# Full attention of a fused two-layer kernel: float32r row tiles for the scores, 1024-key maxima, and weighted sums in runs of eight matmuls

## The chip, the cores and the metric

The kernel runs on one core of one Trainium2 chip. The metric is the time of the whole kernel in microseconds (us) on the device, the median of three runs. Engines are named as in the profile: PE is TensorE (PEld its weight loads), DVE is VectorE, ACT is ScalarE, POOL is GpSimd, SP is SyncE, which issues the DMAs of the attention stages.

## The reference, cut to what matters

The network is a causal mean, a mixture of experts, an attention, the same experts again, and a second layer of the same kind. The change is in the first attention, over T = 2048 tokens of width 128 with 16 heads of width 8:

```python
qkv = x @ W_qkv + b_qkv                      # q, k, v: (tokens, 16 heads, 8)
energy = einsum('bqhe,bkhe->bqhk', q, k)     # every query against all 2048 keys
attn = softmax(energy, axis=-1) / sqrt(E)
out = einsum('bihv,bvhd->bihd', attn, v)
return out.reshape(B, N, E) @ W_out + b_out
```

All of it is float32, and the softmax takes off the maximum of each row.

## The kernel before

The network runs stage by stage, one after the other, each in blocks that all engines enter and leave together. Stages that the text speaks of:

- `project_heads` (L842) makes q, k and v. It writes q and k, each split into three bf16 parts, to DRAM (`parts_scratch`, six DMAs of 512 KB), and waits until they have landed.
- `attend` (L1078) is the attention itself, with `FullHead` as the shape. It is also used with `WindowHead` for the second layer's windowed attention; that use isn't changed.
- `project_out` follows, then `moe` (layernorm, `route`, `experts`), then `attention_wide`, which has its own code (L1644 to L1696) and already works in float32r.

Within `attend`, a head needs the contraction of 8 values in float32 quality. So q and k of a head are stacked as 72 rows of bf16 (three parts of q against three of k, 8 rows each), with 3 more rows of q that hold minus the row maximum in three parts, against ones in k. One matmul of 72 or 75 rows then gives 128 x 512 scores. A head has:

- 64 **max units**: a matmul of queries against 512 keys (`take_max`, L1175) into one of three PSUM banks, and a DVE reduction of 512 columns (L1282).
- 64 **score units**: a matmul of one key tile against 512 queries (`scores`, L1188) into one of three other banks, and an ACT exponential (L1268) into `p`.
- 16 **groups** of weighted sums (`weigh`, L1201): four float32 matmuls, each 128 keys x 32 columns (the values and a column of ones), side by side in four column tiles of the array. Each float32 matmul shows as two instructions.

The order is written out by hand in `step` of each engine. PE works in order: after each score unit of head t it computes a max unit of head t+1, and after every fourth unit a group. The maxima of a head are therefore ready before its scores start; they are negated on DVE (four or five short operations), turned by PE (L1213), copied (L1309), and put into the three rows of `qs` by a DMA that SP issues (L1122, `put_neg`). Stacked rows for the next head come by six DMAs of 96 KB (L1115, L1117). The finished sums of a head are copied by ACT (L1260), turned by PE (L1220) and divided on DVE (L1314, L1316). Heads 0 to 2 and 12 to 15 are written out; heads 3 to 11 run in a loop of three rounds with three heads each.

The waits that matter here are, for score unit v of head t and for its neighbour on ACT:

```python
if not (t.is_at(0) and v < BANKS):
    pe.wait_ge(exp_ready, t.j * V + (v + 1 - BANKS))
```

so unit v needs the exponential of unit v - 3: two exponentials may still be under way or waiting when PE starts.

Of the kernel before, what the change touches and what calls it, by code (L numbers as in the profile page):

```python
# [14 lines left out]
F32 = mybir.dt.float32  # L15
F32R = mybir.dt.float32r
# [8 lines left out]
P = 128  # L25
# [119 lines left out]
def tile_statistics(nc, m, tiles):  # L145


    for i in tiles:
        nc.vector.bn_stats(m.bn[:, i, :], m.x[:, i, :])  # L149
# [776 lines left out]
            sp.wait_ge(parts_stored, 6 * 16)  # L926


class FullHead:

    MAX_UNITS = NT * (T // BANK)
    EXP_UNITS = NT * (T // BANK)
    PV_GROUPS = NT
    P_RING, P_COLS = 4, T
    MASKED = False

    LATE_AT, COPY_AT, TURN_AT, NEG_AT = 2, 3, 8, 58
    EARLY, MAX_OVER = 8, 53

    @staticmethod
    def max_unit(u):
        return u // 4, slice(u % 4 * BANK, (u % 4 + 1) * BANK), None

    @staticmethod
    def exp_unit(v):
        cols = slice(v % 4 * BANK, (v % 4 + 1) * BANK)  # L950
        return v // 4, cols, None, cols, v // 4 % 4

    @staticmethod
    def groups_after(v):
        return max((v - 2) // 4, 0)

    @staticmethod
    def exps_before(g):
        return 4 * g + 4

    @staticmethod
    def groups_before(v):
        return v // 4 - 3

    @staticmethod
    def group(g):
        return [(q, slice(0, BANK), g, g % 4, slice(q * BANK, (q + 1) * BANK), g == 0, g == NT - 1) for q in range(4)]

    @staticmethod
    def out_tiles(attn):  # L970
        return attn.rearrange("p (g c) d -> p c g d", c=4)


class WindowHead:


# [368 lines left out]
def project_out(nc, m, name, w):  # L1345

    bank_ready = m.sem(f"{name}_turned")
    bank_copied = m.sem(f"{name}_turned_copied")
    y_ready = m.sem(f"{name}_y_ready")
    y_added = m.sem(f"{name}_y_added")  # L1350
    with nc.Block() as block:

        @block.tensor
        def _(pe):
            for b in range(NT // 4 + 1):
                if b < NT // 4:
# [12 lines left out]
        def _(act):  # L1369
            for b in range(NT // 4):  # L1370
                act.wait_ge(bank_ready, b + 1)
                nc.scalar.mul(m.xnT[:, b * BANK:(b + 1) * BANK], m.ps[:, b, :], w.out_scale).then_inc(bank_copied, 1)

        @block.vector
        def _(dve):
            for b in range(NT // 4):
                dve.wait_ge(y_ready, b + 1)
                tiles = m.x[:, 4 * b:4 * b + 4, :]
                nc.vector.tensor_tensor(tiles, m.ps[:, 4 + b, :].rearrange("p (c d) -> p c d", d=D), tiles,
                                        ALU.add).then_inc(y_added, 1)  # L1380
                dve.wait_ge(y_added, b + 1)
                tile_statistics(nc, m, range(4 * b, 4 * b + 4))


WIDE_HEADS = 2
# [430 lines left out]
def expert_weights(nc, m, A, layer, ctx, loads_before):  # L1816
# [29 lines left out]
    if layer == 0:  # L1846
# [2 lines left out]
        w.transfers += [(m.w3[:, c], A["L0_ffn_W3"].rearrange("e (c p) d -> c p e d", p=P)[c]) for c in range(FC)]  # L1849
        w.transfers += [(b1, everywhere(A["L0_ffn_b1"])), (b2, everywhere(A["L0_ffn_b2"])),  # L1850
                        (b3, everywhere(A["L0_ffn_b3"]))]
    else:
        w.shared = Named()
        w.shared.up, w.shared.down = m.w2[:, 0, :], m.w2[:, 1, :].rearrange("p (c d) -> p c d", c=FC)
# [51 lines left out]
def memory(nc, ctx):  # L1906
# [52 lines left out]
    m.cos = sb("cos", [P, NT, ROT])  # L1959
    m.sin = sb("sin", [P, NT, ROT])  # L1960
    m.parts_dram = nc.dram_tensor("parts_scratch", (2, 3, D, T), BF16, kind="Internal").ap()
    m.xn_dram = nc.dram_tensor("xn_scratch", (T, D), F32, kind="Internal").ap()
    m.y_dram = nc.dram_tensor("y_scratch", (K * T + SLOT_TILES * P, D), F32, kind="Internal").ap()
    return m
# [75 lines left out]
```

## Time and profile before

| what | value |
|---|---|
| median of three runs | 2408.39 us (2401.84 to 2412.22) |
| span of the profiled execution | 2406.3 us, first to last instruction |
| what lies around the span | 2.1 us against the median of the runs |
| mean granted clock of TensorE | 0.892 |
| busy share of the span | PE 83%, DVE 61%, ACT 45%, POOL 24% |
| the attention that is changed (`attend`) | from 287.1 us to 1109 us of the span |

A granted clock of 1.00 is 2.4 GHz and 0.50 is 1.2 GHz; a value between is a mean over a stretch with both. PE's busy time counts each matmul from its start to its modelled end, and neighbours overlap, so the starts of consecutive matmuls say more of its pace than the durations.

### The profile page before, as it was taken

The page shows a single profiled execution, that of the slowest core. Times are in us where ns is not written, and L with a number is a line of the kernel's source. Part 1 is how long each engine was busy: PE and PEld are TensorE (multiplying, and loading weights), DVE is VectorE, ACT ScalarE, POOL GpSimd, SP SyncE. Part 2 cuts the span into 40 slices and gives each one's busy share as a digit, 9 for nine tenths or more (in the row PEclk, how much of TensorE's full clock was granted, in tenths as well). Part 3 has the DMA queues.
Part 4 walks back from the last instruction along what each step waited for, and adds up shares of the span by engine and source line. Part 5 has one row for each costly group of instructions (what it writes and reads, how often), then busy time and mean ns, then how long its engine had stood idle before and what let it go on. Part 6 is the DMA issues. An engine that isn't in the chain of part 4 may idle for free. (4 is left out here: it accounts for less than half of the span.)

```text
span 2406.3 us, 41291 instructions
## 1 busy us (share of the span) xinstructions
PE 1988.3 (83%) x11510; PEld 973.6 (40%) x11511; DVE 1464.2 (61%) x3129; ACT 1086.5 (45%) x2059; POOL 575.8 (24%) x624
## 2 busy tenths in 40 slices
PE   3598399999999999996796499997794588888794
PEld 3354113233222232323454455545563255555562
DVE  4665488888788888853666654433443555554433
ACT  1233417777677677774233323333233344445332
POOL 1454100000000000000554246662473100000464
PEclk8799659999899999998798699998997688888997
DMA  7012200000000000000012000004012200000012
GB/s 240 22 36 51 80 16 11 11 15 18 12 11 12 19 13 11 11 1 18 25 36 60 1 1 1 1 1 141 22 46 54 83 32 35 36 31 19 22 44 73
DMA packets 62484, 82.73 MB, mean 34 GB/s; under 512 B 10211, under 2 KB 47715, under 8 KB 61795
## 3 DMA queue, kind: packets, MB, share of 16 engines
q1 hardware_dynamic: 52322, 60.07, 7.7%
q0 software_dynamic: 9984, 20.47, 3.3%
q8 instruction: 91, 1.49, 0.3%
q14 instruction: 87, 0.70, 0.1%
HBM read 58.28 MB, written 21.76 MB: 33 GB/s over the span
## 5 line engine op out<-in xcount | busy, mean ns | idle before, releaser
L1282 DVE TENSOR_REDUCE full_part_max<-ps 128x1 f32<-128x512 f32 x1024 | 635.7, 682 | 105.4 <-PE ps L1175 104.4
L1268 ACT ACTIVATE full_p<-ps 128x512 f32<-128x512 f32 x1024 | 539.3, 601 | 273.0 <-PE ps L1188 270.3
L1175 PE MATMUL ps<-full_ks,full_qs 72*128 72x512 bf16 x1024 | 405.7, 404 | 23.8 <-DMA full_ks<-ones_bf 23.8
L1188 PE MATMUL ps<-full_qs,full_ks 75*128 75x512 bf16 x1024 | 387.2, 388 | 9.9 <-issue 5.5
L1201 PE MATMUL ps<-full_p,full_vh 128*32 128x512 f32 x2048 | 277.8, 615 | 0.8 <-ACT full_p L1268 0.7
L1188 PEld LDWEIGHTS ps<-full_qs,full_ks 75*128 75x128 bf16 x1024 | 98.2, 98 | 318.8 <-ACT full_p L1268 234.7
L1268 ACT ACTIVATE window_p<-ps 128x384 f32<-128x384 f32 (+1 forms) x256 | 117.8, 480 | 171.5 <-PE ps L1166 167.8
L1282 DVE TENSOR_REDUCE window_top<-ps 128x1 f32<-128x384 f32 (+1 forms) x256 | 132.5, 538 | 75.0 <-PE ps L1166 74.2
L1175 PEld LDWEIGHTS ps<-full_ks,full_qs 72*128 72x128 bf16 x1024 | 101.3, 99 | 186.6 <-DVE full_part_max L1282 92.6
L1146 POOL COPY full_vh<-xn 128x128 f32 (+1 forms) x16 | 4.6, 295 | 683.5 <-PE ps L1201 683.5
L1640 POOL TENSOR_TENSOR wide_total<-wide_total,wide_p 128x512 f32<-128x512 f32 x112 | 143.1, 1278 | 72.0 <-ACT wide_p L1738 66.3
L1166 PE MATMUL ps<-far,ident_bf 128*128 128x256 bf16 (+1 forms) x512 | 151.4, 298 | 0.0
L1738 ACT ACTIVATE wide_p<-ps 128x512 f32<-128x512 f32 x128 | 76.6, 599 | 160.5 <-PE ps L1663 158.3
L208 PE MATMUL ps<-ident,xn 128*128 128x128 f32 x128 | 29.6, 420 | 144.0 <-DVE xn L183 144.0
L1750 DVE TENSOR_REDUCE wide_part_max<-ps 128x1 f32<-128x512 f32 x128 | 84.8, 688 | 101.1 <-PE ps L1651 101.1
L1175 PE MATMUL ps<-window_ks,window_qs 72*128 72x384 bf16 (+1 forms) x256 | 94.2, 369 | 58.7 <-DMA window_ks<-parts_scratch 33.7
L1188 PE MATMUL ps<-window_qs,window_ks 75*128 75x384 bf16 (+1 forms) x256 | 91.8, 361 | 0.6 <-DMA window_qs<-window_neg_row 0.4
L208 PEld LDWEIGHTS ps<-ident,xn 128*128 128x128 f32 x128 | 24.4, 210 | 147.2 <-DVE xn L183 145.0
L706 DVE TENSOR_TENSOR moe0a_experts_h<-ps,L_b 128x512 f32<-128x512 f32 x78 | 53.9, 691 | 39.5 <-PE ps L662 18.6
L706 DVE TENSOR_TENSOR moe0b_experts_h<-ps,L_b 128x512 f32<-128x512 f32 x78 | 53.9, 691 | 39.5 <-PE ps L662 18.4
L1201 PEld LDWEIGHTS ps<-full_p,full_vh 128*32 128x32 f32 x2048 | 40.5, 108 | 85.7 <-ACT full_p L1268 67.8
L1650 PE MATMUL ps<-wide_k_high,wide_q 128*128 128x512 f32 x128 | 68.6, 536 | 2.4 <-POOL wide_three L1629 2.4
(544 smaller groups left out, 3302.3 us busy)
## 6 DMA issues: line engine op xcount, KB each, us to landing
full_qs<-parts_scratch SPq DMA_DIRECT2D x48, 96.0 KB
full_ks<-parts_scratch SPq DMA_DIRECT2D x48, 96.0 KB
window_qs<-parts_scratch SPq DMA_DIRECT2D x48, 96.0 KB
window_ks<-parts_scratch SPq DMA_DIRECT2D x48, 96.0 KB
L_w<-in_L_ffn_W SPq DMA_DIRECT2D x2, 2048.0 KB, 11.4
L_b<-in_L_ffn_b SPq DMA_DIRECT2D x2, 2048.0 KB, 11.9
xn_scratch<-xn SPq DMA_DIRECT2D x16, 256.0 KB, 2.6
parts_scratch<-full_in_parts SPq DMA_DIRECT2D x6, 512.0 KB, 3.7
```

The source lines that it names most:

```text
L208: last = nc.tensor.transpose(m.ps[:, i // 4, (i % 4) * P:(i % 4 + 1) * P], m.xn[:, i, :], m.ident[:])
L706: nc.vector.tensor_tensor(out[:, t.s % 2, :], ps, bias(e), ALU.add).then_inc(biased, 1)
L1166: return nc.tensor.matmul(sides, m.ident_bf[:], far, start=False, stop=True)
L1175: last = nc.tensor.matmul(bank, qs[t.s][0:ROWS, qt * P:(qt + 1) * P], ks[t.s][0:ROWS, keys], start=True, stop=not head.MASKED)
L1188: last = nc.tensor.matmul(bank, ks[t.s][:, kt * P:(kt + 1) * P], qs[t.s][:, queries], start=True, stop=not head.MASKED)
L1201: last = nc.tensor.matmul(m.ps[q * VC:(q + 1) * VC, OUT_BANK, cols], vh[:, t.s, kt, :], p[:, ring, p_cols], start=start, stop=stop)
L1268: nc.scalar.activation(p[:, ring, p_cols], exp_bank(t, v)[:, 0:queries.stop - queries.start], ACT.Exp, scale=w.scale).then_inc(exp_ready, 1)
L1282: nc.vector.tensor_reduce(to[:, u:u + 1], max_bank(t, u)[:, 0:keys.stop - keys.start], AX.X, ALU.max).then_inc(max_taken, 1)
L1640: nc.gpsimd.tensor_tensor(sums, before, p[:, g % P_RING, :], ALU.add).then_inc(summed, 1)
L1650: nc.tensor.matmul(bank, q, c.k_high[:, h, keys], start=True, stop=False)
L1738: nc.scalar.activation(p[:, g % P_RING, :], m.ps[:, g % BANKS, :], ACT.Exp, scale=w.scale).then_inc(exp_ready, 1)
L1750: nc.vector.tensor_reduce(part_max[:, u:u + 1], m.ps[:, BANKS + g % BANKS, :], AX.X, ALU.max).then_inc(max_taken, 1)
```

## The change

`attention_narrow(..., FullHead)` becomes `attention_full`, with its own `project_full` and `attend_full`; `FullHead` goes. What it does:

- **Stacking.** q and k are split in two float32 parts (the upper bits and the rest). A head's four products fill 32 rows; a 33rd row is zero, rows 34 and 35 of q hold minus the maximum in two parts, against ones. Matmuls are float32r. Keys 0 to 1023 stand in partitions 0 to 63, keys 1024 to 2047 in partitions 64 to 127, and q stands in both halves, so that two matmuls of 33 or 35 rows work in two row tiles of the array, each into a bank of its own.
- **Maxima.** One unit is a pair of matmuls into two neighbouring banks and one DVE reduction of 1024 columns: 32 units per head. Four banks make two such slots.
- **Scores.** One **beat** is a pair of matmuls (two key tiles, 512 queries) and two exponentials: 32 beats per head. Banks 0 to 2 are shared in turn as before, two per beat.
- **Weighted sums.** The two groups of a pair of key tiles are issued one after the other, eight matmuls in a run, 8 runs per head, after beats 6, 11, 15, 19, 23, 27, 31 and beat 3 of the next head. The matmuls are as before.
- **Turning** of the maxima and of the sums now uses one of the two slots; minus the maximum goes by two DMAs.
- **DMAs.** The stacked rows of a head are four DMAs, 768 KB together. `project_full` writes q twice and k once in float32, 12 DMAs of 512 KB. `p` lives in the experts' bias buffers b1 and b2, so these two are loaded again (2 x 2048 KB) in the `route` stage that follows.

The core of the diff:

```diff
+            def take_max(t, u, use, where):
+                i, b = u // 2, u % 2
+                if u == 0:
+                    pe.wait_ge(stacked[t.s], t.turn * 4 * 16)
+                if not (isinstance(use, int) and use < 2):
+                    pe.wait_ge(slot_taken, use - 1)
+                for g in range(2):
+                    rows = slice(g * GROUP, g * GROUP + ZERO + 1)
+                    last = nc.tensor.matmul(where[:, g, :], c.qs[t.s][rows, i * P:(i + 1) * P],
+                                            c.ks[t.s][rows, b * BANK:(b + 1) * BANK], start=True, stop=True)
+                last.then_inc(slot_filled, 1)
+            def scores(t, beat):
+                kp, qc = beat // 4, beat % 4
+                if beat == 0:
+                    pe.wait_ge(neg_rows, (t.j + 1) * 32)
+                if not (t.is_at(0) and beat == 0):
+                    pe.wait_ge(exp_ready, t.j * 2 * BEATS + (2 * beat - 1))
+                for g in range(2):
+                    rows = slice(g * GROUP, g * GROUP + ROWS_USED)
+                    bank = (t.c * 2 * BEATS + 2 * beat + g) % EXP_BANKS
+                    last = nc.tensor.matmul(m.ps[:, bank, :], c.ks[t.s][rows, kp * P:(kp + 1) * P],
+                                            c.qs[t.s][rows, qc * BANK:(qc + 1) * BANK], start=True, stop=True)
+                last.then_inc(scores_ready, 1)
+            def weigh(t, g):
+                kp, half = g // 2, g % 2
+                if g == 0:
+                    pe.wait_ge(v_ready, t.j + 1)
+                    if not t.is_at(0):
+                        pe.wait_ge(out_copied, t.j)
+                pe.wait_ge(exp_ready, t.j * 2 * BEATS + 8 * (kp + 1))
+                for q in range(4):
+                    last = nc.tensor.matmul(m.ps[q * VC:(q + 1) * VC, OUT_BANK, :], vh[:, t.s, kp + 8 * half, :],
+                                            p[kp % 2 * 2 + half][:, q * BANK:(q + 1) * BANK],
+                                            start=(g == 0), stop=(g == G - 1))
+                last.then_inc(pv_done, 1)
...
+            def step(t):
+                used, first = 0, first_use(t)
+                for beat in range(BEATS):
+                    scores(t, beat)
+                    for g in range(G):
+                        if not t.is_at(0) and group_at(g) == beat + BEATS:
+                            weigh(t.shifted(-1), g)
+                    while used < uses(t) and used < (beat + 1) * USES // BEATS - (OUT_AT if t.is_at(LAST) else 0):
+                        kind, head, u = use_of(t, used)
...
+                        used += 1
+                    for g in range(G):
+                        if group_at(g) == beat:
+                            weigh(t, g)
...
+        @block.scalar
...
+                    act.wait_ge(scores_ready, t.j * BEATS + (beat + 1))
+                    for g in range(2):
+                        nc.scalar.activation(p[kp % 2 * 2 + g][:, qc * BANK:(qc + 1) * BANK], m.ps[:, bank, :], ACT.Exp,
+                                             scale=w.scale).then_inc(exp_ready, 1)
+                    if beat == COPY_AT and not t.is_at(0):
+                        copy_out(t.shifted(-1))
...
-                attention_narrow(nc, m, "full", narrow0, FullHead)
+                attention_full(nc, m, "full", narrow0)
+            w.transfers = w.bias_transfers
+            w.loads += 16 * len(w.transfers)
             with nc.cleanup_on_exit():
-                moe(nc, m, "moe0b", w)
+                moe(nc, m, "moe0b", w, load=True)
```

A beat's pair fills banks 2b mod 3 and (2b + 1) mod 3, so `scores` of beat b needs the exponential 2b - 2, the first of the two of the beat before.

## Rows read from the trace of the kernel before

**Rows 1.** Groups, 343 to 1109 us, DVE's largest: busy us, mean ns, idle before.

```profile
L1282 DVE TENSOR_REDUCE full_part_max<-ps 128x1 f32<-128x512 f32 x956 | 595.0, 682 | 86.3 <-PE ps L1175 85.3
```

**Rows 2.** Windows: stretch, length, busy PE, PEld, DVE, ACT, POOL, granted clock, DMA share, GB/s.

```profile
0.00:50.00 50.00, 15.54 (x94) 13.66 (x95) 22.98 (x102) 9.18 (x20) 9.69 (x31) 0.98 0.91 280
...
299.00:343.00 44.00, 41.63 (x72) 7.37 (x72) 42.46 (x75) 0.00 (x0) 0.00 (x0) 0.50 0.04 13
343.00:358.50 15.50, 15.50 (x44) 4.07 (x44) 9.91 (x16) 7.23 (x13) 0.00 (x0) 0.50 0.09 36
395.00:442.00 47.00, 47.00 (x269) 14.11 (x261) 41.45 (x74) 34.06 (x66) 0.30 (x1) 1.00 0.04 14
...
633.40:648.70 15.30, 15.30 (x52) 4.36 (x53) 7.91 (x13) 6.74 (x12) 0.30 (x1) 0.55 0.10 37
1068.00:1104.00 36.00, 32.26 (x184) 7.33 (x180) 0.55 (x2) 31.30 (x61) 0.00 (x0) 1.00 0.00 1
...
1126.00:1156.00 30.00, 10.09 (x66) 9.13 (x66) 20.05 (x67) 3.35 (x6) 6.51 (x4) 0.50 0.02 6
...
1928.00:2160.00 232.00, 198.30 (x2095) 124.03 (x2093) 125.18 (x299) 101.12 (x221) 3.85 (x13) 0.85 0.10 35
```

**Rows 3.** Timeline of DVE at full clock: start us, us, four reductions without a pause.

```profile
569.23 2.48 DVE L1282 TENSOR_REDUCE full_part_max<-ps 128x1 f32<-128x512 f32 x4 [0.36 <-PE ps L1175]
```

**Rows 4.** Timeline of SP: two of the 16 issues of minus the maximum.

```profile
391.64 0.73 SPq L1122 DMA_DIRECT2D full_qs<-full_neg_row  x1
579.18 0.74 SPq L1122 DMA_DIRECT2D full_qs<-full_neg_row  x1
```

**Rows 5.** Timeline of the last head, which has no maxima beside it.

```profile
1081.49 2.06 ACT L1268 ACTIVATE full_p<-ps 128x512 f32<-128x512 f32 x4 [0.33 <-PE ps L1188]
...
1082.14 0.39 PE L1188 MATMUL ps<-full_qs,full_ks 75*128 75x512 bf16 x1 [0.26 <-ACT full_p L1268]
...
1082.46 1.07 PE L1201 MATMUL ps<-full_p,full_vh 128*32 128x512 f32 x8
...
1083.46 0.82 PE L1188 MATMUL ps<-full_qs,full_ks 75*128 75x512 bf16 x3
1083.88 0.60 ACT L1268 ACTIVATE full_p<-ps 128x512 f32<-128x512 f32 x1 [0.33 <-PE ps L1188]
```

**Rows 6.** Timeline of `attention_wide`: float32r matmuls after a run of weighted sums.

```profile
1525.48 0.19 PEld L1661 LDWEIGHTS ps<-wide_q,wide_k_high 128*128 128x128 f32 x1 [0.81 <-ACT wide_p L1738]
1525.48 0.50 PE L1661 MATMUL ps<-wide_q,wide_k_high 128*128 128x512 f32 x1
...
1525.82 0.40 PE L1662 MATMUL ps<-wide_q,wide_k_low 128*128 128x512 f32 x1
...
1526.05 0.39 PE L1663 MATMUL ps<-wide_neg_in,wide_three 128*128 128x512 bf16 x1
```

**Rows 7.** Groups: the windowed attention's reductions of 384 columns.

```profile
L1282 DVE TENSOR_REDUCE window_top<-ps 128x1 f32<-128x384 f32 x224 | 121.0, 555 | 56.2 <-PE ps L1166 55.5
```

**Rows 8.** Timeline: entry of the stage, and the first head at half clock.

```profile
287.07 0.91 SPq L1115 DMA_DIRECT2D full_qs<-parts_scratch  x1
298.94 2.60 PE L1175 MATMUL ps<-full_ks,full_qs 72*128 72x512 bf16 x5 [23.76 <-DMA full_ks<-ones_bf]
343.56 0.63 PE L1188 MATMUL ps<-full_qs,full_ks 75*128 75x512 bf16 x1
344.23 0.60 ACT L1268 ACTIVATE full_p<-ps 128x512 f32<-128x512 f32 x1 [55.87 <-PE ps L1188]
349.67 1.94 PE L1201 MATMUL ps<-full_p,full_vh 128*32 128x512 f32 x8
351.54 0.61 PE L1188 MATMUL ps<-full_qs,full_ks 75*128 75x512 bf16 x1
```

**Rows 9.** Timeline of PE: a jump back in the loop, and the end of the stage.

```profile
633.35 0.39 PE L1188 MATMUL ps<-full_qs,full_ks 75*128 75x512 bf16 x1 [2.86 <-issue]
1107.87 0.66 PE L1220 MATMUL ps<-ident,full_out 128*128 128x128 f32 x4 [0.71 <-ACT full_out L1260]
```

More of the change, by code:

```diff
@@ L926, in _ @@
             sp.wait_ge(parts_stored, 6 * 16)
[L929 to L971, printed above, removed]
 class WindowHead:
@@ new lines, in project_full, with _, low_part @@
+def project_full(nc, m, name, w, c):
+    proj_ready = m.sem(f"{name}_proj_ready")
+    value_ready = m.sem(f"{name}_value_ready")
+    high_ready = m.sem(f"{name}_high_ready")
+    low_ready = m.sem(f"{name}_low_ready")
+    v_ready = m.sem(f"{name}_v_ready")
+    v_copied = m.sem(f"{name}_v_copied")
+    x_added = m.sem(f"{name}_x_added")
+    rows_set = m.sem(f"{name}_rows_set")
+    parts_stored = m.sem(f"{name}_parts_stored")
+    NB = T // BANK
+    with ExitStack() as ctx, nc.Block() as block:
+        parts = ctx.enter_context(nc.sbuf_tensor(f"{name}_parts", [P, 2, T], F32))
+        value, parts = c.p[0], [parts[:], c.p[1]]
+        @block.tensor
+        def _(pe):
+            pe.wait_ge(m.attn_loaded, w.loads)
+            for n in range(2 * NB):
+                if n >= 4:
+                    pe.wait_ge(value_ready, n - 3)
+                nc.tensor.matmul(m.ps[:, n % 4, :], w.qkv[:, n // NB * D:(n // NB + 1) * D],
+                                 m.xnT[:, n % NB * BANK:(n % NB + 1) * BANK], start=True, stop=True
+                                 ).then_inc(proj_ready, 1)
+            for b in range(NB):
+                for k in range(4):
+                    i = 4 * b + k
+                    last = nc.tensor.matmul(m.ps[:, 4 + b, k * D:(k + 1) * D], m.xnT[:, i * P:(i + 1) * P],
+                                            w.qkv[:, 2 * D:3 * D], start=True, stop=True)
+                last.then_inc(v_ready, 1)
+        @block.scalar
+        def _(act):
+            act.wait_ge(m.attn_loaded, w.loads)
+            for n in range(2 * NB):
+                act.wait_ge(proj_ready, n + 1)
+                nc.scalar.activation(value[:, n // NB, n % NB * BANK:(n % NB + 1) * BANK], m.ps[:, n % 4, :],
+                                     ACT.Identity, bias=w.qkv_b[:, n // NB:n // NB + 1]).then_inc(value_ready, 1)
+        @block.vector
+        def _(dve):
+            def low_part(n):
+                X, cols = n // NB, slice(n % NB * BANK, (n % NB + 1) * BANK)
+                dve.wait_ge(high_ready, n + 1)
+                nc.vector.tensor_tensor(parts[X][:, 1, cols], value[:, X, cols], parts[X][:, 0, cols], ALU.subtract
+                                        ).then_inc(low_ready, 1)
+            for n in range(2 * NB):
+                X, cols = n // NB, slice(n % NB * BANK, (n % NB + 1) * BANK)
+                dve.wait_ge(value_ready, n + 1)
+                nc.vector.tensor_scalar(parts[X][:, 0, cols].bitcast(U32), value[:, X, cols].bitcast(U32), SPLIT_BITS, None,
+                                        ALU.bitwise_and).then_inc(high_ready, 1)
+                if n:
+                    low_part(n - 1)
+            low_part(2 * NB - 1)
+            dve.wait_ge(x_added, 1)
+            for b in range(NB):
+                dve.wait_ge(v_ready, b + 1)
+                nc.vector.tensor_tensor(m.v[:, 4 * b:4 * b + 4, :], m.ps[:, 4 + b, :].rearrange("p (k d) -> p k d", d=D),
+                                        w.v_b.unsqueeze(1).to_broadcast([P, 4, D]), ALU.add).then_inc(v_copied, 1)
+            dve.wait_ge(v_copied, NB)
+        @block.gpsimd
+        def _(pool):
+            set_fixed_rows(nc, pool, c, 0, chain(pool, rows_set, [0]))
+            pool.wait_ge(m.attn_loaded, w.loads)
+            nc.gpsimd.tensor_tensor(m.x[:], m.x[:], w.out_b.unsqueeze(1).to_broadcast([P, NT, D]), ALU.add
+                                    ).then_inc(x_added, 1)
+            pool.wait_ge(x_added, 1)
+        @block.sync
+        def _(sp):
+            for n in range(2 * NB):
+                X, cols = n // NB, slice(n % NB * BANK, (n % NB + 1) * BANK)
+                sp.wait_ge(high_ready, n + 1)
+                sp.wait_ge(low_ready, n + 1)
+                for dst in (m.k_dram,) if X else (m.q_dram[:, 0], m.q_dram[:, 1]):
+                    sp.dma_start(dst[:, :, cols], parts[X][:, :, cols]).then_inc(parts_stored, 16)
+            sp.wait_ge(parts_stored, 3 * NB * 16)
@@ new lines, in attention_full @@
+def attention_full(nc, m, name, w):
+    layernorm(nc, m, f"{name}_ln")
+    with ExitStack() as ctx:
+        c = Named()
+        c.ring = 3
+        c.qs = [ctx.enter_context(nc.sbuf_tensor(f"{name}_qs{r}", [P, T], F32R)) for r in range(c.ring)]
+        c.ks = [ctx.enter_context(nc.sbuf_tensor(f"{name}_ks{r}", [P, KEYS], F32R)) for r in range(c.ring)]
+        c.p = [b[:].rearrange("p (r e) f -> p r (e f)", r=2) for b in (m.b1, m.b2)]
+        project_full(nc, m, f"{name}_in", w, c)
+        attend_full(nc, m, name, w, c)
+    project_out(nc, m, f"{name}_out", w)
```

247 lines of the change are left out of this document (added).

## The prediction

> **What bounds the kernel now.** I read the windows first. From 395 to 442 us, about one head, PE is busy for the whole 47.00 us at a granted clock of 1.00 (2.4 GHz), DVE 41.45 and ACT 34.06 [rows 2]: the stage goes at PE's pace. Then the groups: DVE idles for 86 us over the stage, nearly all put down to PE [rows 1]. SP's issues give the length of a head: four heads in 187.54 us, so 46.9 us each [rows 4]. The first scores start at 343.56 and the last sums are turned at 1107.87 [rows 8, 9]; less the last copy on ACT that is 763.7 us for 16 heads. Two of them are longer, where the loop jumps back: PE waits 2.9 us for its instructions, and the 15 us after it run at a granted clock of 0.55 [rows 2, 9].
>
> So a change that takes work from PE can gain, until something else sets the pace. I look for what does.
>
> **The work that is left.** PE: float32r matmuls of 512 columns follow each other every 0.23 us (1525.82 to 1526.05) [rows 6]. If the two of a pair run side by side, a head is 32 + 32 pairs x 0.23 = 14.7 us, and 8 runs of sums. One group takes 1.00 us from its start to the next scores (1082.46 to 1083.46) and 0.32 after the matmul before it, where a plain step would be 0.22 [rows 5]. Its two halves are 0.45 apart, and a second group adds two of them, 0.91. A run of eight is 1.91 + 0.10, so 8 x 2.01 = 16 us. PE then has about 31 to 32 us of work per head, against 46.9.
>
> DVE: back to back, 512 columns come every 0.60 us ((2.48 - 0.68) / 3) [rows 1, 3]. 128 columns cost 682 - 555 = 127 ns, so 512 more 0.53 us [rows 1, 7]: 1.13 us for 1024 columns, 36.2 us per head; DVE's 41.45 us per head less 64 x 0.60 leaves 3.0 for the small operations [rows 2], so 39.2. That is extrapolated; two separate reductions would be the upper end (1.20).
>
> ACT: four exponentials in 2.06 us, one of them 0.60 long, are one every 0.48 to 0.49 us [rows 5], 30.6 us per head and 0.6 for the copy.
>
> By busy time alone the head would fall to DVE's 39.2 us. I don't forecast that, for the reason in the next part.
>
> **The loop between ACT and PE.** Beat b's pair needs the exponential 2b - 2, so behind each pair of scores only one more exponential covers the way back. One turn:
> - first exponential of the beat 0.60 [rows 5];
> - its end to PE's start 0.05 (1081.49 + 0.60 to 1082.14) [rows 5];
> - the weight load, which can't run ahead of the wait: in float32r a matmul that has waited is followed after 0.34, one that hasn't after 0.23, so 0.11 [rows 6];
> - scores start to exponential start 0.43 (1083.46 to 1083.88, rounded) [rows 5], with 0.01 for the second tile.
>
> Together 1.20 us per beat, where ACT's two exponentials take 0.96. PE's pair of maxima (0.23) fits in PE's wait. In a beat with a run the next scores come later: scores to maxima 0.34, maxima to run 0.32, run to scores 1.91, so 2.57 us. ACT has at most one exponential in hand then, and stands for about 1.6 us. Four beats of which one has a run: 3 x 1.20 + 2.57 = 6.17 us. The rule that I take these steps from reproduces the last head of before: there 4 score units and a group come every 2.40 us (1081.49 to 1083.88), and 0.60 + 0.05 + 0.32 + 1.00 + 0.43 is 2.40.
>
> Eight times 6.17 is 49.4 us. To it come 0.2 for ACT's copy in beat 4 (0.48 more on ACT, of which 0.24 is slack) and 0.7 for the two beats that hold two units of maxima, in which the second waits about 0.35 for a slot: reductions of 1.13 in beats of 1.20 leave no room. The turn of the sums (0.66, its end overlapped) fits in PE's wait of 0.63 us in a beat [rows 9]. A head is **50.2 us**, 3.3 more than now. The last head has no maxima beside it: run beats of 0.34 + 0.08 + 1.91 = 2.33 give 8 x 5.93 + 0.2 = 47.6, and before it was 16 x 2.40 = 38.4 and a start: this is where it loses most. 15 x 50.2 + 47.6 = **800.6 us**.
>
> At half clock: scores to exponential is 0.67, and a group to the next scores 1.87 [rows 8]. A beat is 0.60 + 0.05 + 0.11 + 0.67 + 0.01 = 1.44, one with a run 0.53 + 0.56 + 1.87 + 1.71 = 4.67, four beats 9.0; half clock loses 32% of its time. I keep the two jumps (same loop) and the cold start of the first head. Now the first 15 us of the scores are at 0.50 [rows 2]; so 15 x 0.32 = 4.8. The jumps: 2 x 2.8 of waiting, and 20 us at half clock, 6.4. Together 16.8, and the 16 heads take **817.4 us against 763.7: +53.7**.
>
> **The rest of the change.**
> - Entry: now 9 issues of 0.7 to 0.9 us before the first maxima, 11.9 us (287.07 to 298.94, the last wait is for the rows of ones) [rows 8]; four issues after: -5. POOL's clearing of the fixed rows lies in the projection, beside its loads and stores, and is not waited for.
> - Maxima of the first head: 32 x 1.13 for 64 x 0.60 and some: -3.5 (from 299 to 343 PE is at 0.50 but DVE is busy 42.46 of 44 us, so DVE sets this part) [rows 2]. Minus the maximum goes by two DMAs: one issue more, 0.74 [rows 4], +0.8 here. In later heads it is turned in beat 26, some 9 us ahead of its use, against 5 units now; it is hidden, and would cost its excess over those 9 us.
> - `project_full`: 6 MB written for 3 MB. At the 280 GB/s of the first window [rows 2] 22 us from the first parts on, which is up to 5 us later than now; with the two halves of the work already overlapping it may be nothing or 2 less. I take +2.
> - b1 and b2 again, 4 MB issued at the start of `route`: at 280 GB/s 15 us, beside at least 30 us of routing that move 6 GB/s (1126 to 1156) [rows 2]. 0; without that cover up to 15.
> - Fewer, larger stacking DMAs (768 KB per head for 576): no engine waits for them now, and SP issues two fewer per head. 0.
>
> Sum: 53.7 - 5 - 3.5 + 0.8 + 2 = +48. The profiled span 2406.3 becomes 2454; with the 2.1 us around it, 2456 us.
>
> **Bounds of what the trace doesn't show.** No row has float32r matmuls in two row tiles. From below: the weight load hidden and the way to ACT as now, 1.09 per beat and 2.46 with a run, four beats 5.73, a head 46.8, the last 44: 15 x 46.8 + 44.1 + 16.8 = 763, so no change in the stage and -6 for the rest: 2402. From above: the two of a pair one after the other, 0.23 more on every pair: 1.43 and 3.03, four beats 7.3, a head 59.5: about +200 in the stage, 2603. Between them: only the two weight loads follow each other (0.11 apart, as loads to one tile do): 1.31 and 2.68, a head 53.8, +58 on top: 2514. I take side by side, because column tiles do it: the eight instructions of a group are through in 1.07 us where one alone lasts 0.6 [rows 5]. In the Trainium skill, "TensorE: Matmul & The Clock Gate", Part 3, row tiles are said to start 4 ns apart and four of them to give 3.07 times the throughput; no row here shows row tiles, and by that the sum would stay as it is.
>
> **The rivals.**
> 1. *Evacuation bound (faster).* ACT and DVE keep full queues and only DVE's work counts: 39.2 us per head, the last one 36: 15 x 39.2 + 36 + 17 = 641, -123 and -6: 2280. For it: DVE would then be busy nearly throughout, as PE is now. Against it: the three banks allow only one exponential of cover, 0.48 us, and a run alone holds PE for 1.9 us. It decides from the point at which a run with its pairs (2.57) stays under the exponentials in hand. The Trainium skill, "TensorEngine Tiling", Performance Considerations, says that tiling speeds up TensorE but not the evacuation of PSUM, so that the copy may become the bottleneck; by it alone the time would be this 2280. The trace of before agrees only so far that PE, not evacuation, is the bound now. 6%.
> 2. *The lower bound above*: loads hidden or the way through a row tile shorter: 2402 to 2425, no change or nearly. 12%.
> 3. *Pairs not side by side*, wholly or in their loads: 2514 to 2603. 13%.
> 4. *The clock.* PE will pause 0.6 us per beat. For a fall: from 299 to 343 PE issues one matmul every 0.60 us and stays at 0.50 all the while; the windowed attention, with PE busy 198 of 232 us, is at 0.85 [rows 2]. Against: the last head pauses too, PE busy 32.26 of 36 us, at 1.00 [rows 2]. At 0.85 (30% of the time at half clock) the heads lose 10%: +85, 2540; never leaving half clock (9.0 for 6.17), 2806. 12%, nearly all of it the former.
>
> The forecast itself, 2430 to 2485, has 57%.
>
> **Numbers.** Predicted 2456 us. About 0.5% (12 us) is what a measurement of this kernel can tell from no change. Range 2410 to 2550: left out are rival 1 (6%), part of rival 2 (5%) and the far ends of 3 and 4 (7%). Faster by over 0.5% is rival 1 and a little of rival 2: 0.09. Within 0.5%, 2396 to 2420, is most of rival 2: 0.09. Slower: 0.82.
>
> **What would show it.** In the profile after: ACT idle in every beat, about 0.24 us, and 1.6 us after each run, released by PE's scores (`attend_full`); PE's weight loads idle for the exponentials; starts of scores 1.20 apart, 2.57 over a run; heads of about 50 us; pairs of matmuls with starts a few ns apart; DVE with some 10 us of idle per head; the reduction of 1024 columns about 1.21 us long. The prediction is wrong if the score starts in beats without a run are under 1.1 us apart, if a pair takes 0.46, or if the granted clock of the stage is below 0.9.

## The result and the profile after

The changed kernel takes **2741.94 us** (median of 4 runs, 2734.46 to 2744.35), the kernel before 2406.01 us beside it (4 runs, 2401.84 to 2412.22): ratio **1.138**, 95% interval 1.135 to 1.142. I had forecast 2456 us, range 2410 to 2550. It is slower, as forecast, but by 336 us and not by 48.

The page of the kernel after: its span, the granted clock in 40 slices, and the group of the maxima in section 5:

```profile
span 2742.3 us, 38611 instructions
...
PEclk8898556666656656666666997999989878878897
...
L1715 DVE TENSOR_REDUCE full_part_max<-ps 128x1 f32<-128x1024 f32 x512 | 613.6, 1223 | 415.5 <-PE ps L1609 412.3
```

The changed attention, from 287 to 1440 us, fills slices 5 to 21. The digits of the clock there are 5 and 6, so it stays under 0.7. DVE idles 415.5 us ahead of its reductions, 401.5 of them from 343 us on, put down to PE; before it was 86 [rows 1]. The windows say the same (length, busy PE, PEld, DVE, ACT, POOL, granted clock, DMA share, GB/s); the third row is all scores, the next two one head each:

```profile
287.00:296.15 9.15, 0.00 (x0) 0.00 (x0) 0.00 (x0) 1.28 (x1) 5.95 (x7) 0.50 0.79 219
296.15:342.56 46.41, 31.22 (x81) 11.71 (x83) 44.72 (x44) 0.00 (x0) 11.17 (x11) 0.50 0.10 24
342.56:1431.09 1088.53, 923.90 (x4061) 284.12 (x4057) 592.66 (x579) 559.97 (x1037) 3.75 (x13) 0.65 0.04 11
396.00:464.20 68.20, 59.51 (x261) 18.37 (x261) 39.78 (x39) 34.97 (x66) 0.29 (x1) 0.63 0.05 12
464.20:532.40 68.20, 59.02 (x263) 18.23 (x263) 39.89 (x39) 35.16 (x66) 0.29 (x1) 0.65 0.05 13
```

A head is 68.2 us where it was 46.9 [rows 4], and the granted clock 0.63 to 0.65 where it was 1.00 [rows 2]. DVE is busy 39.8 us of a head, as forecast (39.2), ACT 35.0 (forecast 31.2), and both idle for the rest. The largest waits of PE, ACT and DVE in the stage (total us, times, longest) name the two partners of the loop, PE and ACT:

```profile
ACT L_b L1703 <- PE ps L1622: 561.6, 323, 52.1
DVE full_part_max L1715 <- PE ps L1609: 398.3, 259, 4.1
PEld ps L1622 <- ACT L_b L1703: 353.9, 384, 1.3
```

Where the 336 us lie, by the same places in both traces. Start of the kernel to the first scores: 343.56 [rows 8] to 342.56, -1.0. First scores to the turn of the last sums: 764.3 to 1096.3, +332.0. From there to the first matmul of the windowed attention: 795.7 to 793.0, -2.7 (so no cost of the second load of b1 and b2 shows). Windowed attention, whose code is the same: 282.8 to 290.6, +7.8, at a clock of 0.84 and 0.80. The rest: 0.

A stretch of the timeline, behind a run of sums:

```profile
601.55 3.31 PE L1634 MATMUL ps<-L_b,full_vh 128*32 128x512 f32 x16
...
604.80 0.50 PE L1622 MATMUL ps<-full_qs,full_ks 35*128 35x512 f32 x2
...
605.45 3.47 ACT L1703 ACTIVATE L_b<-ps 128x512 f32<-128x512 f32 x6 [3.12 <-PE ps L1622]
...
606.10 0.50 PE L1622 MATMUL ps<-full_qs,full_ks 35*128 35x512 f32 x2 [0.56 <-ACT L_b L1703]
...
607.29 0.51 PE L1622 MATMUL ps<-full_qs,full_ks 35*128 35x512 f32 x2 [0.46 <-ACT L_b L1703]
...
608.48 0.79 PE L1622 MATMUL ps<-full_qs,full_ks 35*128 35x512 f32 x2 [0.39 <-ACT L_b L1703]
```

The run takes 3.31 us, which is half clock, and ACT idles 3.12 us. Then the clock is up: both matmuls of a pair are through in 0.50 us, as one alone was [rows 6], and the beats are 1.19 us apart. At 608.48 it has fallen again (0.79). This repeats all through the stage: **the clock rises at the end of a run or behind it, when PE next does little, and falls before the next run, which needs it.** The 126 runs have a mean granted clock of 0.53, where the stage has 0.65. Of the 511 distances between score pairs ("wholly" to within 0.03 of the clock):

| distance, us (median, count) | wholly at 1.00 | wholly at 0.50 | clock changes within | forecast full / half |
|---|---|---|---|---|
| without a run | 1.19 (186) | 1.49 (112) | 1.20 (87) | 1.20 / 1.44 |
| over a run of eight | none | 4.72 (66) | 4.27 (60) | 2.57 / 4.67 |

What the same distances take at full clock can be read from e9_rows_all below, which issues the same instructions: medians 1.19 and 2.52 us, means 1.22 and 2.73, since two beats of a head hold two units of maxima (3.15) and the loop jumps twice. By the means the 511 distances would make about 814 us (an estimate: 385 x 1.22 + 126 x 2.73), near the 817 of the forecast. They make 1088.5: some 41 us too many in the 385 without a run, some 234 in the 126 with one.

### The profile page after: what moved, and what is told of

Same layout as the page of the kernel before. It is cut to its first block and busy times, and to the rows that moved or that the text cites. A ratio compares the mean times of both kernels' runs of the same rounds, so it can differ in the third digit from the quotient of the medians.

```text
span 2742.3 us, 38611 instructions
## 1 busy us (share of the span) xinstructions
PE 2161.7 (79%) x11492; PEld 1043.0 (38%) x11511; DVE 1447.7 (53%) x2601; ACT 1094.4 (40%) x2043; POOL 597.8 (22%) x642
## 3 DMA queue, kind: packets, MB, share of 16 engines
q8 instruction: 88, 1.44, 0.2%
## 5 line engine op out<-in xcount | busy, mean ns | idle before, releaser
L1715 DVE TENSOR_REDUCE full_part_max<-ps 128x1 f32<-128x1024 f32 x512 | 613.6, 1223 | 415.5 <-PE ps L1609 412.3
L1703 ACT ACTIVATE L_b<-ps 128x512 f32<-128x512 f32 x1024 | 556.2, 596 | 580.4 <-PE ps L1622 562.0
L1622 PE MATMUL ps<-full_qs,full_ks 35*128 35x512 f32 x1024 | 324.5, 631 | 164.6 <-ACT L_b L1703 162.8
L1634 PE MATMUL ps<-L_b,full_vh 128*32 128x512 f32 x2048 | 446.0, 1022 | 0.0
L1622 PEld LDWEIGHTS ps<-full_qs,full_ks 35*128 35x128 f32 x1024 | 119.6, 230 | 526.6 <-ACT L_b L1703 354.9
L1609 PE MATMUL ps<-full_ks,full_qs 33*128 33x512 f32 x1024 | 271.4, 538 | 35.8 <-DMA full_ks<-k_halves_scratch 21.9
L1609 PEld LDWEIGHTS ps<-full_ks,full_qs 33*128 33x128 f32 x1024 | 132.5, 255 | 91.6 <-DVE full_part_max L1715 45.3
L1634 PEld LDWEIGHTS ps<-L_b,full_vh 128*32 128x32 f32 x2048 | 76.1, 157 | 235.2 <-ACT L_b L1703 144.4
L706 DVE TENSOR_TENSOR moe0b_experts_h<-ps,L_b 128x512 f32<-128x512 f32 x78 | 53.9, 692 | 39.8 <-PE ps L662 17.6
```

Of the source, the lines that this page charges most:

```text
L706: nc.vector.tensor_tensor(out[:, t.s % 2, :], ps, bias(e), ALU.add).then_inc(biased, 1)
L1609: last = nc.tensor.matmul(where[:, g, :], c.qs[t.s][rows, i * P:(i + 1) * P], c.ks[t.s][rows, b * BANK:(b + 1) * BANK], start=True, stop=True)
L1622: last = nc.tensor.matmul(m.ps[:, bank, :], c.ks[t.s][rows, kp * P:(kp + 1) * P], c.qs[t.s][rows, qc * BANK:(qc + 1) * BANK], start=True, ...
L1634: last = nc.tensor.matmul(m.ps[q * VC:(q + 1) * VC, OUT_BANK, :], vh[:, t.s, kp + 8 * half, :], p[kp % 2 * 2 + half][:, q * BANK:(q + 1) * ...
L1703: nc.scalar.activation(p[kp % 2 * 2 + g][:, qc * BANK:(qc + 1) * BANK], m.ps[:, bank, :], ACT.Exp, scale=w.scale).then_inc(exp_ready, 1)
L1715: nc.vector.tensor_reduce(part_max[:, u:u + 1], where.rearrange("p a k -> p (a k)"), AX.X, ALU.max).then_inc(slot_taken, 1)
```

## The experiments

All edits are to the changed kernel, except where the kernel before is named. "Stage" is the first to the last start of scores; its clock is the granted one of the profiled execution. Each ratio is against executions of the kernel before taken beside that run.

| run | median us | ratio to before, 95% | stage us | clock |
|---|---|---|---|---|
| after | 2741.9 | 1.138 (1.135 to 1.142) | 1088.5 | 0.65 |
| e1_fill128 | 2697.7 | 1.121 (1.110 to 1.131) | 1059 | 0.77 |
| e2_fill33 | 2763.7 | 1.148 (1.142 to 1.154) | 1111 | 0.68 |
| e3_runs4 | 2511.2 | 1.043 (1.034 to 1.052) | 875.8 | 0.82 |
| e4_fill_runs4 | 2849.5 | 1.186 (1.179 to 1.193) | 1151 | 0.66 |
| e5_rows64 | 2629.7 | 1.094 (1.091 to 1.097) | 979.9 | 0.77 |
| e7_fill_plain | 2534.1 | 1.054 (1.050 to 1.057) | 890.3 | 0.92 |
| e8_runs4_even | 2546.2 | 1.057 (1.052 to 1.062) | 893.2 | 0.80 |
| e9_rows_all | 2519.4 | 1.048 (1.043 to 1.053) | 869.7 | 0.91 |
| e10_rows_all_runs4 | 2426.3 | 1.009 (1.005 to 1.012) | 778.0 | 0.98 |
| before | 2406.0 | 1 | 761.5 | 0.98 |
| e6_before_runs8 | 2460.5 | 1.023 (1.021 to 1.025) | 814.7 | 0.96 |
| e11_before_rows35 | 3019.5 | 1.257 (1.251 to 1.263) | 1369.3 | 0.50 |
| e12_before_rows128 | 2383.3 | 0.991 (0.988 to 0.993) | 746.8 | 1.00 |

### More matmuls, shorter runs

**e1_fill128**: one matmul of 128 rows and 384 columns, whose result is overwritten, ahead of each pair of maxima.

```diff
+                nc.tensor.matmul(where[:, 0, 0:3 * P], m.ident_bf[:], m.far[:], start=True, stop=True)
                 for g in range(2):
```

> The changed kernel with one matmul more ahead of each pair of maxima: 128 rows, bf16, 384 columns (0.16 us at full clock), written into the slot's bank and overwritten by the pair, so the output stays as it is. Theory A (the clock: PE's pairs of 33 to 35 rows with pauses are too light a load, and only the granted clock of 0.65 separates the forecast from the result): the granted clock of the attention rises to about 1.00, beats without a run stay at 1.19 us, and the time falls to about 2485 us although PE has 512 matmuls more to do. Theory B (PE's work or the loop between ACT and PE is too long in itself, the clock is only an effect of the waiting): the clock stays near 0.65 and the time rises by 512 x 0.16 to 0.3 us, to 2800 or more.

**e2_fill33**: the pair of maxima is issued twice.

```diff
-                for g in range(2):
+                for g in (0, 1, 0, 1):
```

> The changed kernel with each pair of maxima computed twice into the same two banks: two float32r matmuls of 33 rows more per unit (0.23 us at full clock for both), the same filling of PE's pauses as in e1_fill128 or more, but with few rows of the array. If the pauses alone hold the clock down, this raises it as e1_fill128 does, to about 2490 us. If the active rows count, the clock stays well below that of e1_fill128 (0.65 to 0.8) and the time stays above 2650 us.

**e3_runs4**: the sums in runs of four, each in a beat of its own.

```diff
-        return 6 if g < 2 else 5 + 2 * (g | 1)
+        return 6 + g if g < 2 else 5 + 2 * g
```

> The changed kernel with the weighted sums in runs of four matmuls instead of eight, every second beat (after beats 6, 7, 9, 11, 13, ... 31, 33, 35). At a fixed full clock four beats would take 2 x 1.20 + 2 x 1.66 = 5.7 us instead of 6.17, at half clock 8.9 instead of 9.2. Theory A1 (load is averaged, four-matmul runs use PE's pauses better): faster, about 2640 us. Theory A2 (the clock rises only behind a long fully busy stretch such as a run of eight): the clock falls from 0.65 towards 0.5 and the time rises to 2780 or more.

**e4_fill_runs4**: both edits, the filling of e1 and the runs of e3.

> Both: the 128-row matmul ahead of each pair of maxima, and runs of four. Theory A: clock about 1.00, a head of 8 x (5.7 + 0.2) + 0.9 = 48 us, about 2420 us, near the kernel before (2406), no faster than it by more than 1%. Theory B: above 2700 us.

Measured. Filling with 128 rows raises the clock from 0.65 to 0.77 and 48 of the runs now lie at full clock, but a beat with a run then takes 2.97 us, not 2.52, and at half clock 5.40, not 4.72: 44 us gained in all, in two executions that lie 37 apart. That is neither the 2485 of theory A nor the 2800 of theory B. The doubled pairs of 33 rows bring 0.03 of clock and cost 22 us, as expected if the active rows count. Runs of four bring most, 231 us, more than theory A1 expected: beats with a run of four are 1.66 us at full clock and 3.01 at half, heads at full clock 48.3 us; but episodes of tens of us at half clock are left. Both together are worse than either (beats with a run 2.11 and 3.58; the four executions lie between 2810 and 2870 us, and the stage and clock are those of the lowest). So it is not true that any added matmul of 128 rows helps: in a beat that has a run it lengthens the path at either clock, and in e4 the clock is lower with it (0.66) than in e3 without (0.82), which no run here explains.

### Where the filling goes, and how evenly the runs lie

**e7_fill_plain**: two of the filling matmuls, only in beats without a run; runs of eight as in the change.

```diff
+                for _ in range(fill):
+                    nc.tensor.matmul(where[:, 0, 0:3 * P], m.ident_bf[:], m.far[:], start=True, stop=True)
...
+                            light = not any(group_at(g) % BEATS == beat for g in range(G))
-                            take_max(head, u, first + used, slot(t, used))
+                            take_max(head, u, first + used, slot(t, used), fill=2 if light else 0)
```

> The changed kernel with two added matmuls of 128 rows and 384 columns, whose result is overwritten, before the pair of maxima, in the beats without a run of sums alone. Runs stay eight long. They should last about 0.16 us each at full clock, inside PE's wait of about 0.9 us per beat. Theory A (the clock falls in the beats without sums because PE does too little there): the stage's granted clock goes to 0.9 or more, heads to about 50 us, the time to 2450 to 2520. Theory B (matmuls of another row count between the row tiled pairs don't count, or cost more than they bring, as with runs of four): clock under 0.8 and 2690 us or more.

**e8_runs4_even**: runs of four after every second beat without exception.

```diff
-        return 6 if g < 2 else 5 + 2 * (g | 1)
+        return 5 + 2 * g
```

> The changed kernel with the sums in runs of four after every second beat without exception (beats 5, 7, ... 31, and 1, 3 and 5 of the next head); the earlier version with runs of four left three beats in a row without sums at the start of each head. Theory A (three or more beats in a row without sums are what makes the clock fall): drops are left only at the two loop jumps and the start, the stage's granted clock is 0.93 or more, heads are 48 to 49 us, the time is 2420 to 2450. Theory B (one run of four every second beat is too little at any place, the clock falls by chance of phase): clock about 0.82 and 2490 to 2530 us, as with the uneven spacing (2511).

e7 falls on theory A's side in the clock (0.92): the stage shows 652 more matmuls on PE, and the kernel is **208 us faster** than the change, with nothing else altered. Its heads are 52 to 59 us, not 50, and its 2534 us lie 14 above the range expected. Distances without a run stay at 1.20 us, and the 95 over a run at full clock have a median of 2.58, the value that the prediction's rule gives as 2.57 (15 of them, in the beats with two units of maxima, take 3.77):

```profile
339.50:1229.80 890.30, 836.15 (x4713) 286.73 (x4709) 583.04 (x579) 560.21 (x1037) 3.78 (x13) 0.92 0.05 13
```

That is the plainest sign that the lost time is the clock's: adding work to PE gives most of it back. e8 falls on theory B's side and a little beyond (2546). Two windows of it, in the first heads and in the fourth:

```profile
344.00:488.00 144.00, 135.06 (x506) 39.87 (x504) 81.47 (x78) 70.06 (x130) 0.29 (x1) 0.50 0.04 11
...
552.00:637.00 85.00, 79.18 (x299) 23.36 (x295) 45.13 (x45) 39.48 (x73) 0.29 (x1) 0.50 0.04 10
```

The order of work is the same in all heads but the first, yet some run at 0.50 for 85 to 144 us and later ones at 1.00 (48 us each): with runs of four a low clock can stay low. Even spacing is no cure, and my theory of the three beats without sums fell.

### The rows of the array

**e5_rows64**: the pair of scores takes 64 rows each; the added rows of q are zero.

```diff
-        link(nc.gpsimd.memset(c.qs[r][zero, :].bitcast(F32), 0.0))
+        link(nc.gpsimd.memset(c.qs[r][ones, :].bitcast(F32), 0.0))
...
-                    rows = slice(g * GROUP, g * GROUP + ROWS_USED)
+                    rows = slice(g * GROUP, (g + 1) * GROUP)
```

> The pairs of scores take 64 rows each instead of 35; the added rows of q hold zeros, so nothing else changes, neither instructions nor waits. Theory A (the clock answers to how much of the array a pair drives, rows counted): the stage's granted clock rises from 0.65 to 0.75 or more and the time falls by 80 us or more, to about 2650 or less. Theory B (it answers to how long PE stands between the pairs, whatever their height): 0.65, heads of 68 us and 2742 us, within 15 us.

**e9_rows_all**: minus the maximum moves to the last two rows of each half, maxima take 62 rows and scores 64; the added rows of q are set to zero as in e5.

```diff
-ZERO, NEG_ROWS = STACK, STACK + 1
-ROWS_USED = STACK + 3
+ZERO, NEG_ROWS = STACK, GROUP - 2
+ROWS_USED = GROUP
...
-                    rows = slice(g * GROUP, g * GROUP + ZERO + 1)
+                    rows = slice(g * GROUP, g * GROUP + NEG_ROWS)
```

> The changed kernel with both pairs at the full height of their row tile: scores 64 rows (minus the maximum now in the last two), maxima 62 rows (the added rows of q are zero). Instructions, waits and order stay. Scores alone at 64 rows gave a granted clock of 0.77 in the stage and 2630 us. Theory A (the clock answers to rows driven as well as to time): the maxima bring about as much again, clock 0.87 or more, heads of 50 to 55 us, 2480 to 2540 us. Theory B (the gain was one of the scores' place ahead of the wait, or of phase, and saturates): clock 0.80 or less, 2600 us or more.

**e10_rows_all_runs4**: e9 with the runs of e8.

> The same rows, and the sums in runs of four after every second beat. Runs of four alone gave heads of 46 to 49 us at full clock, but episodes of 20 to 150 us at half clock, 2546 us in all. Theory A (rows count): the episodes are gone or short, clock 0.93 or more, 16 heads of about 47.5, and 2380 to 2430 us, level with the kernel before or a little under. Theory B (a run of four every second beat holds a low clock low, whatever the rows): an episode of 50 us or more is left, and 2480 us or more.

**e11_before_rows35**: the kernel before, with fewer rows.

```diff
-                last = nc.tensor.matmul(bank, qs[t.s][0:ROWS, qt * P:(qt + 1) * P], ks[t.s][0:ROWS, keys],
+                rows = slice(0, ROWS if head.MASKED else 33)
+                last = nc.tensor.matmul(bank, qs[t.s][rows, qt * P:(qt + 1) * P], ks[t.s][rows, keys],
```

and `slice(0, 35)` for the scores. The products of the lower parts and minus the maximum are left out of this kernel's result.

> The kernel before with fewer rows: its bf16 matmuls of the full attention take 33 rows for the maxima and 35 for the scores, where they took 72 and 75, so the products of the lower parts and minus the maximum are left out of this kernel's result. Nothing else changes. Theory A (rows driven count for the clock also where PE never stands): the stage's granted clock falls below 0.93 and the time rises above 2440 us. Theory B (rows count only for a PE that pauses; one that is busy throughout keeps its clock): 0.97 or more and 2404 us, within 12 us.

Theory A holds in all four. In e9 three heads run wholly at full clock. One of them, with no loop jump in it:

```profile
943.57:994.70 51.13, 39.23 (x266) 13.73 (x263) 39.94 (x39) 35.14 (x65) 0.29 (x1) 1.00 0.07 18
```

So a head with runs of eight takes 51.1 us at full clock, where the prediction had 50.2. The other two hold a loop jump and take 54.2 and 54.0. The windows of the stage in e5, e9, e10 and e11, in this order, one kernel to a fence:

```profile
342.60:1322.50 979.90, 799.90 (x4059) 254.88 (x4055) 590.52 (x579) 560.20 (x1037) 3.78 (x13) 0.77 0.04 12
```

```profile
344.00:1213.70 869.70, 677.16 (x4060) 227.34 (x4056) 590.27 (x579) 560.25 (x1037) 3.75 (x13) 0.91 0.05 13
```

```profile
339.40:1117.40 778.00, 636.70 (x4069) 205.16 (x4065) 588.48 (x579) 560.30 (x1037) 3.76 (x13) 0.98 0.06 15
```

```profile
346.90:1716.20 1369.30, 1368.72 (x4091) 307.94 (x4089) 675.50 (x1075) 607.24 (x1038) 3.81 (x13) 0.50 0.02 7
```

e5 and e9 issue the same instructions as the change. Rows of zeros alone take 109 us off the stage with the scores, and 219 with the maxima too; DVE's and ACT's busy times don't move (590 and 560 us). In e10 the clock is back at 0.98 and the time within 1% of the kernel before. A stretch of e10 shows beats of 1.29, 1.66 with a run of four, and 1.20:

```profile
501.11 0.50 PE L1622 MATMUL ps<-full_qs,full_ks 64*128 64x512 f32 x2
...
502.40 0.49 PE L1622 MATMUL ps<-full_qs,full_ks 64*128 64x512 f32 x2 [0.56 <-ACT L_b L1703]
...
503.07 1.07 PE L1634 MATMUL ps<-L_b,full_vh 128*32 128x512 f32 x8
504.06 0.50 PE L1622 MATMUL ps<-full_qs,full_ks 64*128 64x512 f32 x2
...
505.26 0.50 PE L1622 MATMUL ps<-full_qs,full_ks 64*128 64x512 f32 x2 [0.46 <-ACT L_b L1703]
```

e11 is the reverse and the sharpest: PE is busy 1368.7 of 1369.3 us, with neighbouring matmuls of scores and maxima 0.40 to 0.43 us apart, so it never pauses, and still the granted clock is 0.50 from the first scores to the last:

```profile
499.43 0.63 PE L1176 MATMUL ps<-full_ks,full_qs 33*128 33x512 bf16 x1
...
499.85 0.63 PE L1190 MATMUL ps<-full_qs,full_ks 35*128 35x512 bf16 x1
...
500.28 0.63 PE L1176 MATMUL ps<-full_ks,full_qs 33*128 33x512 bf16 x1
```

A head is 87.7 us for 46.9. The one thing changed in the instructions is 33 and 35 rows for 72 and 75. So pauses aren't needed for the clock to stay low. The values change with it, as minus the maximum is missing; in e5, e9 and e12 the added rows are zeros that change no product, so there the rows act without the values.

### The kernel before, varied

**e6_before_runs8**: its sums in runs of eight.

```diff
-        return max((v - 2) // 4, 0)
+        return 2 * max((v - 2) // 8, 0)
...
```

> The kernel before, with nothing changed but that two groups of weighted sums are issued one after the other, eight matmuls in a run after every eighth score unit, instead of four after every fourth. Theory A (runs of eight by themselves cost time, since the exponentials in hand don't cover 1.9 us): PE waits for ACT behind each run, a head grows by up to 8 x 0.5 us, and the time is 2430 or more. Theory B (runs of eight are harmless while PE is the engine that sets the pace and stays busy): 0.2 us fewer of spacing per pair of groups, 1.6 us per head, about 2380, granted clock of the stage still 0.97 or more.

Theory A. The clock stays (0.96), but the time grows by 56 us. The timeline behind a run that begins at 405.12 us:

```profile
405.12 1.92 PE L1203 MATMUL ps<-full_p,full_vh 128*32 128x512 f32 x16
...
407.40 3.53 ACT L1272 ACTIVATE full_p<-ps 128x512 f32<-128x512 f32 x7 [1.74 <-PE ps L1190]
...
407.62 4.87 DVE L1286 TENSOR_REDUCE full_part_max<-ps 128x1 f32<-128x512 f32 x8 [0.73 <-PE ps L1177]
...
410.76 0.39 PE L1177 MATMUL ps<-full_ks,full_qs 72*128 72x512 bf16 x1 [0.21 <-DVE full_part_max L1286]
```

DVE stands 0.73 us in the run, then has eight reductions in a row, and PE soon waits for it. DVE is busy 38.59 of 47 us where it was 41.45 [rows 2]: the stage goes by DVE's pace between runs and by PE's in them. A run of four is short enough to be covered by what ACT and DVE hold; one of eight is not, in this kernel either.

**e12_before_rows128**: the kernel before with scores of 128 rows and maxima of 125, added rows zero, in the full and the windowed attention.

```diff
-        qs = [sb(f"qs{r}", [AUG, T], BF16) for r in range(RING)]
-        ks = [sb(f"ks{r}", [AUG, T], BF16) for r in range(RING)]
+        qs = [sb(f"qs{r}", [P, T], BF16) for r in range(RING)]
+        ks = [sb(f"ks{r}", [P, T], BF16) for r in range(RING)]
...
-                sp.dma_start(qs[t.s][ROWS:AUG, :].rearrange("a (i p) -> a i p", p=P), neg_row[:]
+                sp.dma_start(qs[t.s][P - 3:P, :].rearrange("a (i p) -> a i p", p=P), neg_row[:]
...
+            for r in range(RING):
+                for c in (qs[r], ks[r]):
+                    nc.vector.memset(c[P // 2:P, :].bitcast(F32), 0.0).then_inc(cleared, 1)
...
```

> The kernel before with both attentions that share its code at full height: scores of 128 rows and maxima of 125, where they were 75 and 72; the added rows are zero on both sides, and minus the maximum stands in the last three. DVE clears the rows first, up to 2 us ahead of the first stacking in each of the two. Theory A (rows driven raise the clock wherever a stage is below 1.00): the full attention has only the two drops at the loop jumps to give back, at most 6 us; the windowed one, 232 us at 0.85, rises to 0.93 or more and gives back 5 to 20 us; together 2380 to 2398, where before has 2400 to 2406. Theory B (72 rows were already enough, the drops come of PE's standing alone): both stages keep their clock, and the time is the same or up to 4 us longer.

It is 0.9% faster than the kernel before, within what theory A expected: 2383.3 us against 2404.6 beside it (6 and 11 runs), ratio 0.991 (0.988 to 0.993). The windows of the kernel before, windowed and full attention, and then those of e12, full and windowed:

```profile
1903.57:2186.32 282.75, 246.33 (x2548) 151.21 (x2548) 153.11 (x366) 122.84 (x270) 3.85 (x13) 0.84 0.09 33
343.56:1105.03 761.47, 751.32 (x4092) 222.33 (x4090) 616.41 (x1075) 544.02 (x1038) 3.84 (x13) 0.98 0.04 12
```

```profile
344.00:1090.10 746.10, 736.39 (x4089) 218.80 (x4088) 614.37 (x1074) 542.46 (x1038) 3.81 (x13) 1.00 0.03 12
1887.12:2153.00 265.88, 227.06 (x2548) 142.15 (x2549) 152.44 (x366) 122.31 (x270) 3.81 (x13) 0.91 0.10 35
```

The full attention gives back 15 us, more than the 6 that theory A allowed. Some 6 of them lie in the first head, 46.1 us for 52.3, which theory A left out: the clock is up at 344 us, with the first scores, where it was 358.5. The rest lies mostly at the loop jumps, behind which the clock is low for 3 us in all, where it was 20. The windowed one gives back 17 at a clock of 0.91, somewhat under the 0.93 expected. Together that is 32 in the profiled executions, which are 30 apart; the medians are 21 apart.

## Why the prediction was wrong

**The step that failed** is "I keep the two jumps (same loop) and the cold start": the sum took half clock in these 35 us alone and left the clock at 1.00 everywhere else. Rival 4 came true, to which I had given 12%, "nearly all of it" to a granted clock of 0.85. It was 0.65 over the stage, which takes 332 us more and not 54.

**The row that misled me.** Against rival 4 I set the last head of before, in which PE pauses and stays at 1.00 [rows 2]. I took pauses for what matters and compared only those. But that head's matmuls have 75 rows, the change's have 33 and 35. e11 shows that with 33 and 35 rows the clock is 0.50 with no pause at all, e9 that with 62 and 64 rows it is 0.91 with all the change's waits. Both count: e7 raises the clock with more matmuls in the same pauses, e10 with rows and shorter runs. In the Trainium skill, "TensorE: Matmul & The Clock Gate", "A second HAM failure mode: psum-queue depth-cycling" says that frequent small pauses between groups of matmuls make the clock swing; the trace of after agrees (pauses of 0.39 to 0.56 us between pairs, 0.65), but e11, without pauses, is at 0.50.

**Its price.** At half clock the prediction had four beats at 9.0 us; measured 3 x 1.49 + 4.72 = 9.19. What it lacked is where the half clock falls. It spread it evenly: at 0.65, 70% of the time at half clock and a loss of 32% there give 800.6 / (1 - 0.70 x 0.32) = 1032 us for the heads. Measured are some 1095, since full clock was granted mostly in beats that wait for ACT, where it saves 0.30 us, and never over the whole of one of the 126 distances with a run, where it would save 2.2.

The other steps:
- **Side by side.** Right: the two starts of a pair are 3 ns apart (0 to 8), the pair is through in 0.50 us. Rival 3 is out. The 0.6 us of one matmul of a group that the prediction set against 1.07 stands in no line of rows 5; over 395 to 1100 us of the kernel before its mean is 0.61.
- **The loop between ACT and PE.** Right, in its parts too: 1.19 us for 1.20, made of 0.60 for the exponential, 0.05 to PE's start and 0.54 from there to the next exponential, for 0.60, 0.05 and 0.55. Over a run at full clock it is 2.52 in e9 and 2.58 in e7, for 2.57. The head of 51.1 us in e9 stands against 50.2: the two beats with two units of maxima cost 0.63 more each, where 0.35 was put. The terms of the prediction make 50.3, and the loss at half clock 31%, not 32; neither slip matters.
- **Rival 1, evacuation bound**: out. DVE is busy 39.8 us of a head, as forecast (39.2), and idles 28; even in e10, at a clock of 0.98, the heads without a loop jump or a drop of the clock are 46.4 to 48.5 us.
- **Rival 2**: out as an end of the loop; its 1.09 per beat is the shortest of the 186 distances, not the median.
- **Runs.** The prediction costed them through ACT alone, which held at full clock (2.52 and 2.58). By e6, runs of eight cost 56 us in the kernel before too.
- **Reduction of 1024 columns**: 1.22 us long and 1.13 apart (three in 3.48 us, less one of 1.22, by two), forecast 1.21 and 1.13. The working shown there gives 1.11, as four times 127 ns is 0.51 us and not 0.53.
- **Entry.** From the first stacking DMA to the first maxima 6.3 us (289.84 to 296.15) for 11.9: -5.6, forecast -5. `project_full` +2.8, forecast +2. First maxima +1.8, forecast -3.5 + 0.8: 40 units lie ahead of the first scores, not 32, since 8 of the next head are early, and 8 units are now 16 of the old.
- **b1 and b2**: 0, as forecast (793.0 us for 795.7).

Not settled: by how much rows and by how much time each set the clock, why with runs of four the same order of work holds 0.50 in some heads and 1.00 in others, and why the filling of e1 lowers the clock when it is added to runs of four (e4).

## What to carry to other kernels

Before packing small matmuls side by side, or cutting rows of the contraction, compare the granted clock and the rows of the stage; if PE then waits for another engine, half the clock can cost more than the packing saves. Rows of zeros cost no time on PE in any run here and kept or raised the clock: fill the contraction up where the granted clock is below 1.00. Keep runs of accumulating matmuls shorter than what the evacuating engines hold in hand (four, not eight, here), and look at which clock the longest runs lie, not only at the mean.

## What the runs showed of the hardware

- In the kernel before, with PE busy nearly throughout, the granted clock of the stage went with the rows of the matmuls: 33 and 35 bf16 rows 0.50 (PE busy 1368.7 of 1369.3 us); 72 and 75 rows 0.98; 125 and 128 rows 1.00. In the changed kernel, with its pauses: 33 and 35 rows 0.65, 33 and 64 rows 0.77, 62 and 64 rows 0.91. Rows of zeros count.
- A full-height matmul beside row tiled pairs is not free: in beats with a run it added 0.45 us (2.97 for 2.52), though its 384 columns alone would take about 0.17 at full clock (an estimate from the 0.23 between matmuls of 512 columns [rows 6]). In beats without a run it hid in PE's wait (1.19 us with it and without).
